# A two-block transformer on one core: the value products of the decay attention in two halves of 256 columns

**Profiler page.** One profiled execution on the slowest core, in us unless ns is written; L12 is line 12 of the kernel. 1 busy time (PEld: TensorE's weight loads), 2 busy tenths in 40 slices (PEclk: granted clock), 3 DMA queues, 4 the chain that ended last, 5 costly groups with the idle time before them and its releaser, 6 DMA issues. The chain is left out here.

```text
span 4440.8 us, 62480 instructions
## 1 busy us (share of the span) xinstructions
PE 3284.1 (74%) x19405; PEld 1190.4 (27%) x19517; DVE 3139.2 (71%) x7961; ACT 2059.0 (46%) x4212; POOL 309.2 (7%) x361
## 2 busy tenths in 40 slices
PE   2588885942887887878859488888867857888677
PEld 1122222621111111111136222222215522222155
DVE  6576763557888887888646598989875566767354
ACT  2267772333354554545533344544442216676422
POOL 1011111014000000000000000000010021111100
PEclk9699995965799999999969778988887978999779
DMA  2211102957112112120020401111110030111100
GB/s 62 60 35 27 35 13 55 253 140 174 35 37 64 42 46 61 46 60 21 17 55 0 120 20 47 28 41 34 33 45 15 19 90 19 35 28 27 47 12 19
DMA packets 119797, 224.34 MB, mean 51 GB/s; under 512 B 30062, under 2 KB 72622, under 8 KB 116174
## 3 DMA queue, kind: packets, MB, share of 16 engines
q1 hardware_dynamic: 119520, 220.94, 19.2%
HBM read 168.76 MB, written 82.99 MB: 57 GB/s over the span
## 5 line engine op out<-in xcount | busy, mean ns | idle before, releaser
L1034 ACT ACTIVATE Ex<-bank 128x512 f32<-128x512 f32 (+3 forms) x3328 | 1575.2, 524 | 1130.5 <-PE bank L950 509.4
L1063 DVE CUSTOM_DVE_ANT_0 waste<-bank,tab_m 128x512 bf16<-128x512 f32 (+3 forms) x1792 | 1051.1, 627 | 125.4 <-PE bank L892 123.6
L1057 DVE TENSOR_REDUCE mx<-bank 128x2 f32<-128x1024 f32 (+3 forms) x768 | 708.2, 956 | 286.3 <-PE bank L903 214.5
L892 PE MATMUL bank<-KA,QA 64*128 64x512 bf16 (+3 forms) x1792 | 644.5, 399 | 240.3 <-DVE mx L1063 126.8
L920 PE MATMUL bank<-Ex,V_sb 128*9 128x512 f32 (+3 forms) x6656 | 794.1, 551 | 17.0 <-ACT Ex L1034 16.2
L1098 DVE TENSOR_TENSOR bank<-bank,tab_e 128x512 f32<-128x512 f32 (+1 forms) x1088 | 647.9, 623 | 170.7 <-PE bank L935 151.6
L935 PE MATMUL bank<-QA,KA 64*128 64x512 bf16 (+3 forms) x2816 | 635.2, 361 | 152.1 <-ACT Ex L1034 130.0
L1509 DVE SCALAR_TENSOR_TENSOR x_sb<-bank,weight,x_sb 128x128 f32 x1088 | 307.4, 344 | 272.3 <-PE bank L1425 271.2
L899 PE MATMUL bank<-KA,QA 64*128 64x512 bf16 (+3 forms) x1536 | 263.6, 347 | 139.7 <-DVE mx L1057 68.3
L935 PEld LDWEIGHTS bank<-QA,KA 64*128 64x128 bf16 x2816 | 169.0, 94 | 719.6 <-ACT Ex L1034 640.4
L1425 PEld LDWEIGHTS bank<-w_down,h 128*128 128x128 f32 x2176 | 284.3, 194 | 185.6 <-issue 114.8
(11 more groups left out here) (154 smaller groups left out, 2316.8 us busy)
## 6 DMA issues: line engine op xcount, KB each, us to landing
q_d<-split SPq DMA_DIRECT2D x128, 96.0 KB, 2.0
k_d<-split SPq DMA_DIRECT2D x128, 96.0 KB, 2.0
QA<-q_d SPq DMA_DIRECT2D x128, 96.0 KB
KA<-k_d SPq DMA_DIRECT2D x128, 96.0 KB
ol_d<-Ov SPq DMA_DIRECT2D x512, 18.0 KB
QA<-q_d SPq DMA_DIRECT2D x128, 64.0 KB
KA<-k_d SPq DMA_DIRECT2D x128, 64.0 KB
O<-ol_d SPq DMA_DIRECT2D x16, 512.0 KB, 8.0
```

What stands on the lines that cost most here:

```text
L892: nc.tensor.matmul(bank[base][:, 0:width], QA[b][rows_of(h), pair_of(h), i * P:(i + 1) * P], KA[b][rows_of(h), pair_of(h), m * CH:m * CH + ...
L1034: nc.scalar.activation(Ex[:, u % 2, h, 0:CH - q0], score_bank(it, u, x)[:, 0:CH - q0], ACT.Exp).then_inc(exped.sem, 1)
L1057: nc.vector.tensor_reduce(mx[:, h::2, i, m], psum[:, base:base + 2, 0:width], AX.X, ALU.max).then_inc(m_taken.sem, 1)
L1063: nc.vector.tensor_tensor_reduce(out=waste[:, n % 2, 0:width], in0=bank[base][:, 0:width], in1=tab_m[g % 2][:, h, c0:c0 + width], scale=1. ...
```

**Starting point.**

| what | value |
|---|---|
| time, median of 3 | 4420.82 us |
| the profiled execution's own time | 4442.67 us |
| its span | 4440.8 us |
| TensorE matmul busy (PE) | 3284.1 us, 74% |
| VectorE busy (DVE) | 3139.2 us, 71% |
| ScalarE busy (ACT) | 2059.0 us, 46% |
| steps of the decay attention | about 1141 to 2238 us of the span |
| in it: PE, DVE, ACT busy | 902.32, 908.61, 571.56 us |
| in it: granted TensorE clock | 0.95 of full |

**Reference program.**

```python
attn_scores = einsum('bhqd,bhkd->bhqk', q, k) / sqrt(D)
decay_masks = dp[:, :, None, None] ** abs(t[:, None] - t[None, :])
decay_mask = einsum('hnqk,hn->hqk', decay_masks, softmax(mix_weights))
attn_probs = softmax(attn_scores * decay_mask[None])
out = einsum('bhqk,bhkd->bhqd', attn_probs, v)
```

**Patch.** The value products of unit u-1 are issued in two parts in the decay attention. Columns 0 to 255 of the chunk stay behind the fourth slot of unit u; columns 256 to 511 come behind the first slot of unit u+1, that is, after that unit's first score, the first scores of the next step that belong there, and the lowering that is due. The semaphore that tells of a finished sum goes up with the second part. The last unit's products stay in one piece. The other attentions keep their order.

```diff
-                    def values(g, b, it, u):
+                    def values(g, b, it, u, columns=(0, CH), last=True):
                         I, j, q0 = units[u]
+                        c0, c1 = max(q0, columns[0]), columns[1]
                         pe.wait_ge(*exped((it * U + u + 1) * GH))
...
                         for h in range(GH):
-                            ins = nc.tensor.matmul(bank[O_BANK][32 * h:32 * h + VW, q0:CH],
-                                                   V_sb[:, b, g, j, h * VW:(h + 1) * VW], Ex[:, u % 2, h, 0:CH - q0],
-                                                   start=first, stop=chunk_end[u])
-                        ins.then_inc(summed.sem, 1)
+                            ins = nc.tensor.matmul(bank[O_BANK][32 * h:32 * h + VW, c0:c1],
+                                                   V_sb[:, b, g, j, h * VW:(h + 1) * VW], Ex[:, u % 2, h, c0 - q0:c1 - q0],
+                                                   start=first and c0 == q0, stop=chunk_end[u] and last)
+                        if last:
+                            ins.then_inc(summed.sem, 1)
+
+                    LEFT, RIGHT = (0, CH // 2), (CH // 2, CH)
...
                             if full and k >= LAG and not far[slots[k - LAG][0]]:
                                 lower_scores(b, it, *slots[k - LAG])
+
+                            if full and x == 0 and u > 1:
+                                values(g, b, it, u - 2, RIGHT)
                             if x == PER - 1:
-                                if u > 0:
+                                if u > 0 and full:
+                                    values(g, b, it, u - 1, LEFT, False)
+                                elif u > 0:
                                     values(g, b, it, u - 1)
...
                         if full:
+                            values(g, b, it, U - 2, RIGHT)
                             for k in range(len(slots) - LAG, len(slots)):
```

**Forecast.** VectorE was taken to bound the decay attention, waiting for near scores behind value bursts. Saving 2.8 us a step, 42 us over 15 steps, with the split's 41 us hidden, took 4421 to 4380 us; 8 in 10 between 4360 and 4424.

**After the run.** The edit hardly moved the run time (+0.27%).

The changed kernel took 4438.88 us (median of 15 runs, 4423.62 to 4450.5) beside 4424.38 us for the kernel before (15 runs, 4415.97 to 4438.75): the ratio is 1.0027, with a 95% interval of 1.0014 to 1.0040. By the ratio it is slower by about 12 us (the medians differ by 14.5), where 42 us less were forecast. The latter is longer than any of the 15 timed runs of its kernel, so the two differ by 3 us in all; within the stage they differ by more.

A forecast was written before the change was run, and what follows sets the result against it.

The forecast's parts named there:

- What bounds the stage: Decay attention: VectorE sets the pace, busy 908.6 of 1097 us; its waits for near units' first scores add up to 104.5 us.
- The near score comes 0.47 us earlier, and 0.4 us of each wait goes: Far-to-near edges: the score stands behind half a burst, 0.65 instead of 1.12 us; some waits are shorter than 0.47.
- The failing step: After far-to-near edges: the second part runs while VectorE works on the near score, then a first score.
- The term of 2.8 us a step: Decay attention: seven far-to-near edges a step at 0.4 us each, 42 us saved over 15 steps.
- The split adds 0.17 us of TensorE work per unit, 41 us in all, hidden: Value bursts of 240 units: two parts cost TensorE more, but it waits for the others throughout, so nothing shows.
- The way to the other side that was named: Second part delays later scores, VectorE runs dry one slot later, 41 us show: near 4455 us; slower by over 0.5%: 0.09.

**Why the prediction was wrong.**

The forecast was 4380 us, 42 us faster; measured was 4438.88 against 4424.38 us, ratio 1.0027 (1.0014 to 1.0040). In what follows a step of the decay attention is one group of heads and one batch entry; it goes through 16 units, near and far by turns. VectorE multiplies the scores of near units by the decay, and between these it works on the first scores of the next step.

**Main cause.** TensorE's clock, which the prediction left out, falls to 1.2 GHz a second time within a step in five of the 15 steps that were compared: three that wait for the next group's decay table, and the steps behind two of them. Those five take 11.3 us more (374.5 against 363.2), the other ten 1.4 us less (682.8 against 684.2). The waits for the table itself are alike, 16.6 us before and 17.0 after. At full clock the new order saves almost nothing that could make up for it, because VectorE's wait mostly moves.

**What bounds the stage: right.** VectorE sets the pace and waits for the near unit's first score behind the value burst; that wait was 0.76 us at the edge that was read.

**The near score comes 0.47 us earlier, and 0.4 us of each wait goes: nearly so, but other waits took it back.** The score starts 0.56 us behind the start of the burst instead of 0.97. Over the 105 edges of the 15 steps VectorE's waits for a near unit's first score fell from 71 to 40 us, 0.30 us each. But its waits ahead of the other multiplications rose by 16 us, and those ahead of first scores of the next step by 17. The failing step is the sentence that the second part runs while VectorE "has the near score and then a first score to work on". At three of the seven edges of a step no first score stands between VectorE's first two multiplications; the second one now waits for its score, which stands behind the other half of the burst (0.36 us at one such edge, at full clock). In far units the second half stands ahead of scores too, and there VectorE waits for first scores. From near unit to near unit, the six pairs of a near and a far unit that ran at full clock in both kernels in one step sum to 51.30 instead of 51.47 us. The term of 2.8 us a step measured 0.2.

**The split adds 0.17 us of TensorE work per unit, 41 us in all, hidden: the size was wrong.** With both halves left at the old place, the kernel took 4423.73 us, ratio 0.9989 (0.9975 to 1.0002). The next score started 0.99 us behind the start of sixteen instructions, against 0.97 behind eight. The 0.17 came in part from busy times, which count the modelled end of a burst's last matmul once for every burst: eight instructions of 256 columns show as 0.62 us busy, and the next one starts after 0.55. A part that stands by itself does cost: each half holds the next score back by 0.55 us, 1.10 for two against 0.97 for one piece.

**The way to the other side that was named, that VectorE runs dry one slot later and the 41 us show, did not come as described.** VectorE does run dry one instruction later, but that returns the gain, and the 41 us did not show. The loss came by the clock. It is caused by the order: the split alone has no second stretch at half clock (0.95 granted, 1044.4 us for 15 steps); with the whole burst moved behind the first score 47 stretches at half clock begin in 15 steps instead of 14, and the kernel took 4472.94 us, ratio 1.0088 (1.0068 to 1.0108). With TensorE kept busier by repeated scores in the changed kernel, the second stretches in these 15 steps went, and they took 1046.2 us instead of 1057.3, in spite of some 4.5 us more work for TensorE in each. The whole kernel did not gain by that (4439.54 us): its last step took 65.1 us instead of 56.5, with 13.7 us at half clock instead of 3.4. By the pairs of units in the profiled execution of the changed kernel, the nine in these five steps that fell into a second stretch took 14 us more than the same pairs at full clock in other steps.

**Another way to lose time, which the prediction did not name, is not seen.** A unit's sum is finished later in the new order, and ScalarE's exponentials wait for it. But in neither kernel does the trace put a wait of an exponential in the 15 steps down to value products; they wait for lowered scores, 501 us in sum against 491 before.

**What the new order is worth without second stretches.** With a second buffer for the decay table, which takes the transfer's wait out of both kernels, the changed kernel took 4411.71 and the one before 4409.46 us (0.9946 and 0.9947 of before): no difference is left. In both, steps settle at 68.3 us, the changed kernel spending more of the first pair of units at half clock (6.5 us against 3.4). With repeated scores in both, the changed order was the faster one by 15.7 us, 4439.54 against 4455.23. But of its 17.0 us in 15 steps 14.1 lie in the first pairs of units, which are partly at half clock; the other seven pairs give 0.17 us a step, as at full clock without the repeated scores. Why the first pair is shorter there was not tried and stays open. So does what holds the step at 68.3 us.

**The clock ahead of a second fall.** Ahead of one such second fall TensorE is busy 2.41 of 3.40 us. Shortly ahead of each of the five falls it idles twice, for 0.2 to 0.4 us and then for 0.8 us, until VectorE is done with a bank of scores. The Trainium skill, "TensorE: Matmul & The Clock Gate", section "A second HAM failure mode: psum-queue depth-cycling", tells of a like case in another kernel: short idle times between groups of matmuls, from cycling through banks, make the clock swing between its two levels. The trace agrees, with 170 us at half clock in 1057.3 us. But the 14th step of the changed kernel has the same two waits, 0.36 us and 0.83 us (up to 2081.58 and 2083.99 us), and its clock stays full there. Why a second stretch comes in some steps and not in others with the same order of work stays open.

**What to carry to other kernels.**

When work is moved out of one wait, write down the next two instructions of the engine that waits, and what each needs: here the second one needed what had been put behind the first. Where TensorE is busy for most of the time but not all, look at its granted clock by step before and after; an order that leaves it slack in another place can cost more at half clock (14 us here) than it saves (0.2 us a step). Judge the cost of a split by the start of the next instruction, not by the sum of busy times.

**What the runs showed of the hardware.**

- Value products on float32 data into four groups of output rows: eight instructions of 512 columns hold the next matmul back by 0.97 us, eight of 256 by 0.55 us, sixteen of 256 in a row by 0.99 us. At half clock eight of 256 hold it back by 0.97 us (1802.66 to 1803.63 us in the changed kernel).
- More work for TensorE made steps shorter: with some 4.5 us of repeated scores in each step, 15 steps took 1046.2 instead of 1057.3 us, at 0.95 instead of 0.92 of the clock. The 16th step took 65.1 us instead of 56.5, at 0.90 instead of 0.97.
- Two orders of work can settle at one length though one saves a little in most of the step: with two table buffers both orders came to steps of 68.3 us and kept them for ten steps or more, with pairs 2 to 8 at 59.78 and 59.64 us.
